# Summing a chunk's messages in pieces on TensorE, with the next chunk's products between them, in a two-layer graph network kernel

**Trace summary.** How to read it: one execution, slowest core, us unless ns; L and a number is a source line. 1 busy time by engine, 2 the same in 40 slices (tenths; PEclk the granted TensorE clock), 3 DMA queues, 4 the chain that set the end, 5 groups by cost and what they waited for, 6 DMA issues and landing times.

```text
span 3830.3 us, 94059 instructions
## 1 busy us (share of the span) xinstructions
PE 2826.9 (74%) x18180; PEld 2525.9 (66%) x18180; DVE 1966.4 (51%) x8392; ACT 1902.2 (50%) x12716; POOL 2832.2 (74%) x3011
## 2 busy tenths in 40 slices
PE   2877787778777867787757777777777777777777
PEld 2776676667676766676656666666666666666666
DVE  7435555555555555555424454445444544454444
ACT  7324444443444344434325566556555655565554
POOL 7677777777777777777657777777777777777775
PEclk9865666565656566666678888888888888888888
DMA  7222223222322232223222222222222222232222
GB/s 206 50 73 71 68 68 76 71 68 68 76 71 68 68 79 68 68 70 77 67 66 68 75 76 72 73 76 75 72 73 76 75 72 74 74 77 72 74 75 62
DMA packets 290704, 286.02 MB, mean 75 GB/s; under 512 B 137115, under 2 KB 235429, under 8 KB 288825
## 3 DMA queue, kind: packets, MB, share of 16 engines
q0 software_dynamic: 95872, 196.34, 20.2%
q1 hardware_dynamic: 179503, 65.68, 7.2%
q10 hardware_dynamic: 14765, 19.20, 1.8%
HBM read 248.89 MB, written 32.06 MB: 73 GB/s over the span
## 4 chain that ended last, share of the span: by engine, by line
POOL 38%; issue 22%; PE 22%; ACT 9%; DVE 5%; ACTq 2%; DMA 1%; DVEq 1%; POOLq 0%; SPq 0%
POOL gath L626 38%; PE psum L1350 11%; ACT columns_act L773 5%; PE psum L1327 4%; PE psum L1355 2%; DVE onehot L1073 2%; ACT gath L875 2%; PE psum L1294 1%; ACTq L769 1%; ACT node_rows_buf L701 1%; PE psum L1323 1%; DVE gath L1092 1%; DVE rel L1067 1%; DMA node_rows_buf<-in_x 0%; ACT deg L722 0%
## 5 line engine op out<-in xcount | busy, mean ns | idle before, releaser
L626 POOL DMA_INDIRECT gath<-a_table,idst x1495 | 1410.8, 944 | 494.4 <-issue 452.2
L626 POOL DMA_INDIRECT gath<-h_table,idst x1437 | 1358.5, 945 | 455.3 <-issue 436.8
L1350 PE MATMUL psum<-onehot,gath 128*128 128x112 f32 x6192 | 1173.0, 368 | 519.3 <-DVE gath L1092 411.7
L1350 PEld LDWEIGHTS psum<-onehot,gath 128*128 128x128 f32 x6192 | 1099.4, 275 | 562.4 <-DVE gath L1092 387.0
L1092 DVE TENSOR_TENSOR gath<-gath,psum 128x1024 f32<-128x1024 f32 (+2 forms) x388 | 454.7, 1172 | 1030.0 <-PE psum L1327 517.1
L773 ACT COPY columns_act<-early_rows 128x1 f32 x5376 | 537.5, 187 | 334.1 <-issue 333.9
L773 ACT COPY columns_act<-node_rows_buf 128x1 f32 x5888 | 587.8, 187 | 225.9 <-issue 223.0
L1323 PE MATMUL psum<-w_rbf_s,feats 6*128 6x128 f32 x3064 | 463.0, 361 | 6.0 <-ACT columns_act L773 4.3
L1115 DVE COPY columns_dve<-node_rows_buf 128x1 f32 x2944 | 347.1, 154 | 210.8 <-issue 210.8
L1073 DVE TENSOR_TENSOR onehot<-rel,psum 128x896 f32<-128x896 f32 x392 | 425.4, 1085 | 38.5 <-issue 22.6
L1323 PEld LDWEIGHTS psum<-w_rbf_s,feats 6*128 6x128 f32 x3064 | 416.7, 256 | 38.6 <-issue 31.6
(11 more groups left out here) (151 smaller groups left out, 1998.1 us busy)
## 6 DMA issues: line engine op xcount, KB each, us to landing
gath<-a_table,idst POOLq DMA_INDIRECT x1495
gath<-h_table,idst POOLq DMA_INDIRECT x1437
early_rows<-in_ef SPq DMA_DIRECT2D x195, 64.0 KB
win_b<-b_table SPq DMA_DIRECT2D x196, 56.0 KB
feats<-in_rbf SPq DMA_DIRECT2D x382, 12.0 KB
idst<-in_ids SPq DMA_DIRECT2D x382, 8.0 KB
node_rows_buf<-in_x ACTq DMA_DIRECT2D x5, 1120.0 KB
h_table<-node_rows_buf ACTq DMA_DIRECT2D x5, 1120.0 KB
```

The costliest lines, as they stand in the source:

```text
L626: pool.indirect_dma_start(out=gath[0:rows, r, t, :], out_offset=None, in_=table, in_offset=bass.IndirectOffsetOnAxis(ap=idst[0:rows, r, t: ...
L1350: last = nc.tensor.matmul(ps_sum, messages[:, t, :], onehot[0:rows, r % 2, t, :], start=(t == 0), stop=(t == k - 1))
```

**Starting point.**

| | before |
|---|---|
| measured, median of 3 runs (lowest to highest) | 3831.04 us (3827.08 to 3834.67) |
| profiled execution: its time, its span | 3832.11 us, 3830.3 us |
| GpSimd (POOL) busy | 2832.2 us, 74% |
| TensorE (PE) busy | 2826.9 us, 74% |
| VectorE (DVE), ScalarE (ACT) busy | 1966.4 us (51%), 1902.2 us (50%) |
| gathers of layer 0 and of layer 1 | 1437 and 1495 in the loops, 0.945 and 0.944 us each, mostly 0.30 us apart |
| granted TensorE clock, 200 to 1900 us and 2100 to 3800 us | 0.61 to 0.62 and 0.86 |

**Task.**

```python
# inputs: x [12500, 128], src and dst [200000], edge_attr_16, edge_attr_6 (f32)
h = relu(layernorm(x))
# layer 0
x_edge = h[src] * (edge_attr_6 @ W_rbf.T)
s = zeros_like(h).at[dst].add(x_edge)
x = x + silu(s @ W1.T + b1) @ W2.T + b2
h = relu(layernorm(x))
# layer 1
m = silu(concat([h[src], h[dst], edge_attr_16]) @ W1 + b1) @ W2 + b2
agg = segment_sum(m, dst)
x = x + silu(concat([h, agg]) @ W3 + b3) @ W4 + b4 + h
```

**Change tried.** TensorE no longer sums a chunk in one run. In layer 0 it sums 4 tiles, projects the sum of the chunk before, makes the next chunk's products, and sums the other 4. In layer 1 it sums 3 tiles, turns the next one-hot matrix, projects, sums 2 more tiles, makes the next products, and sums the last 3 and the counts. Layer 1's sums alternate between two PSUM banks, and ScalarE copies the sum of the chunk before after the silu of this one; its column fills of a step are no longer split around that copy. At the layer change the sync engine loads the index numbers of layer 1's first four chunks without waiting for the block of x that layer 1 adds its result to; that load goes after them. The block's bias product goes ahead of the wait for its input, in both layers. In the last chunks of layer 0 one block product and the load of ScalarE's silu table come earlier.

```diff
--- before.py
+++ after.py
@@ -75,6 +75,8 @@
 PLAIN_OCTETS = ((1, 2), ())
 FIRST_FILLED = (3, 1)
 TURN_STEPS = 5
+SUMMED_AHEAD0 = (4, 4)
+SUMMED_AHEAD1 = (3, 5)
 TURNS = NODE_TILES // BT
 COLUMN_NAMES = ("act0", "act1", "dve0")
 LOT = 16
@@ -210,8 +212,14 @@
 
         ps_pre = psum[:, 0:2, :].rearrange("p a (k f) -> p (a k) f", f=HID)
         ps_oht = psum[:, 2, :].bitcast(BF16)
-        ps_sum = psum[:, 3, 0:WINDOW]
-        ps_deg = psum[0:1, 3, 256:256 + WINDOW]
+        def ps_sum(layer, r):
+
+            return psum[:, 5 if layer and r % 2 else 3, 0:WINDOW]
+
+        def ps_deg(r):
+
+            return psum[0:1, 5 if r % 2 else 3, 256:256 + WINDOW]
+
         ps_proj = psum[:, 4, 0:WINDOW]
         ps_m2t, ps_m23, ps_mb23 = psum[:, 4, 0:HID], psum[:, 5, 0:HID], psum[0:1, 5, HID:2 * HID]
 
@@ -552,8 +560,13 @@
                             for r in range(RING):
                                 load_chunk(layer, q, (1, 0), r, slot_used=OCTET)
                     else:
-                        for s in range(OCTET):
-                            load_chunk(layer, q, s // RING, s % RING)
+                        for r in range(RING):
+                            load_chunk(layer, q, 0, r)
+                        with sp.If(q < 1):
+                            sp.wait_ge(xh_stored, done(32 * BLOCKS))
+                            load_block(x_block[:, :], xh_table, 0, xh_in)
+                        for r in range(RING):
+                            load_chunk(layer, q, 1, r)
 
                     def load_step(p, s):
                         load_chunk(layer, q, group(s, p), s % RING)
@@ -589,8 +602,6 @@
 
             edge_sweeps(0, store_first, load_first)
             sp.wait_ge(zeros_stored, 16)
-            sp.wait_ge(xh_stored, done(32 * BLOCKS))
-            load_block(x_block[:, :], xh_table, 0, xh_in)
             edge_sweeps(1, store_second, load_second)
             sp.wait_ge(out_stored, done(32 * BLOCKS))
             sp.wait_ge(weights_loaded, 16 * N_WEIGHTS)
@@ -716,11 +727,11 @@
                                                     bias=edge_nmr[:, pair % 2, n:n + 1], scale=edge_rstd[:, pair % 2, n:n + 1])
                     last.then_inc(edge_h_ready, 1)
 
-            def copy_sums(layer, g):
+            def copy_sums(layer, g, r):
                 act.wait_ge(summed[layer], RING + g + 1)
                 if layer == 1:
-                    nc.scalar.copy(deg[:, :], ps_deg)
-                nc.scalar.copy(sums[:, :], ps_sum).then_inc(sums_copied[layer], 1)
+                    nc.scalar.copy(deg[:, :], ps_deg(r))
+                nc.scalar.copy(sums[:, :], ps_sum(layer, r)).then_inc(sums_copied[layer], 1)
 
 
             def silu_block(j, layer, bias):
@@ -804,14 +815,14 @@
             normalise_edges(0)
             normalise_piece(4)
             normalise_edges(1)
-            copy_sums(0, 0)
-            copy_sums(0, 1)
+            copy_sums(0, 0, 0)
+            copy_sums(0, 1, 1)
             for pair in range(2, RING):
                 normalise_edges(pair)
-                copy_sums(0, 2 * pair - 2)
-                copy_sums(0, 2 * pair - 1)
-            copy_sums(0, OCTET - 2)
-            copy_sums(0, OCTET - 1)
+                copy_sums(0, 2 * pair - 2, 0)
+                copy_sums(0, 2 * pair - 1, 1)
+            copy_sums(0, OCTET - 2, 0)
+            copy_sums(0, OCTET - 1, 1)
             act.wait_ge(m2_turned, 1)
             nc.scalar.copy(m2_t[:, :], ps_m2t).then_inc(m2_turned_copied, 1)
             act.wait_ge(m23_done, 1)
@@ -823,10 +834,10 @@
             with act.Fori(0, n_sweeps) as q:
                 with act.If(q > 0):
                     for s in range(OCTET):
-                        copy_sums(0, q * N_CHUNKS + s)
+                        copy_sums(0, q * N_CHUNKS + s, s)
                 def octet(p):
                     for s in range(OCTET):
-                        copy_sums(0, q * N_CHUNKS + p * OCTET + s)
+                        copy_sums(0, q * N_CHUNKS + p * OCTET + s, s)
                         if isinstance(p, int):
                             for g in turns(p, s):
                                 place_nodes(q, g)
@@ -848,13 +859,13 @@
                     act.wait_ge(acc_added[0], done(q * N_CHUNKS + OCTETS * OCTET - LAST_LEAD))
                     block_part0(2, BLOCKS - LEFT)
                 for r in range(RING):
-                    copy_sums(0, q * N_CHUNKS + OCTETS * OCTET + r)
+                    if r == RING - 1:
+                        nc.scalar.activation(warm[:, :], b1_s[0:1, 0:1], ACT.Silu)
+                    copy_sums(0, q * N_CHUNKS + OCTETS * OCTET + r, r)
                     for last_r, s in ((0, 5), (2, 8), (2, 7)):
                         if r == last_r:
                             with act.If(early > 0):
                                 block_part0(s, BLOCKS - LEFT)
-
-            nc.scalar.activation(warm[:, :], b1_s[0:1, 0:1], ACT.Silu)
 
             act.wait_ge(acc_added[0], done(n_sweeps * N_CHUNKS))
             with act.Fori(early * (BLOCKS - 1), BLOCKS) as j:
@@ -875,21 +886,20 @@
                 nc.scalar.activation(gath[0:rows, r, 0:k, :], gath[0:rows, r, 0:k, :], ACT.Silu
                                      ).then_inc(messages_ready, 1)
 
-            def step(q, i, r, fills=()):
+            def step(q, i, r, fills=(), first=False):
                 g = q * N_CHUNKS + RING * number(i) + r
                 silu_messages(q, i, r)
+                if not first:
+                    copy_sums(1, g - 1, r + 1)
                 if following(i, r):
                     copy_turned(q, *following(i, r))
-                for name, first, end in fills:
-                    fill_columns(1, q, i[0], name, first, first + LOT)
-                copy_sums(1, g)
-                for name, first, end in fills:
-                    fill_columns(1, q, i[0], name, first + LOT, end)
+                for name, lo, end in fills:
+                    fill_columns(1, q, i[0], name, lo, end)
 
             with act.Fori(0, n_sweeps) as q:
                 copy_turned(q, 0, 0)
                 for s in range(OCTET):
-                    step(q, s // RING, s % RING)
+                    step(q, s // RING, s % RING, first=(s == 0))
                 with act.Fori(1, OCTETS) as p:
                     for s in range(OCTET):
                         step(q, group(s, p), s % RING, ACT_FILLS[1].get(s, ()))
@@ -904,6 +914,7 @@
                     silu_block(BLOCKS - LEFT, 1, {})
                 for r in range(RING):
                     step(q, LAST, r)
+                copy_sums(1, (q + 1) * N_CHUNKS - 1, RING - 1)
             act.wait_ge(acc_added[1], done(n_sweeps * N_CHUNKS))
             with act.Fori(early * (BLOCKS - 1), BLOCKS) as j:
                 silu_block(j, 1, {})
@@ -1334,25 +1345,29 @@
                         last = nc.tensor.transpose(ps_col[:, n, :], columns[name][:, :], ident[:, :])
                 last.then_inc(products_ready[layer], 1)
 
-            def sum_messages(layer, q, i, r, early_h=False):
+            def sum_messages(layer, q, i, r, first, end, early_h=False):
 
                 k, rows = shape_of(i, r)
                 g = q * N_CHUNKS + RING * number(i) + r
 
-                pe.wait_ge(sums_copied[layer], done(g))
-                pe.wait_ge(onehot_ready[layer], g + 1)
-                if layer:
-                    pe.wait_ge(messages_ready, g + 1)
-                else:
-                    pe.wait_ge(mixed[0], done(g + 1))
+                if first == 0:
+                    if layer == 0:
+                        pe.wait_ge(sums_copied[0], done(g))
+                    pe.wait_ge(onehot_ready[layer], g + 1)
+                    if layer:
+                        pe.wait_ge(messages_ready, g + 1)
+                    else:
+                        pe.wait_ge(mixed[0], done(g + 1))
                 messages = gath_of(g) if early_h else gath[0:rows, r, :, :]
-                for t in range(k):
-                    last = nc.tensor.matmul(ps_sum, messages[:, t, :], onehot[0:rows, r % 2, t, :],
+                for t in range(first, min(end, k)):
+                    last = nc.tensor.matmul(ps_sum(layer, r), messages[:, t, :], onehot[0:rows, r % 2, t, :],
                                             start=(t == 0), stop=(t == k - 1))
+                if end < k:
+                    return
                 if layer == 1:
                     oh = onehot[0:rows, r % 2, 0:k, :].bitcast(BF16)
                     for t in range(k):
-                        last = nc.tensor.matmul(ps_deg, ones_h[0:rows, :], oh[:, t, 1:2 * WINDOW:2],
+                        last = nc.tensor.matmul(ps_deg(r), ones_h[0:rows, :], oh[:, t, 1:2 * WINDOW:2],
                                                  start=(t == 0), stop=(t == k - 1))
                 last.then_inc(summed[layer], 1)
 
@@ -1378,10 +1393,11 @@
                                                ident[0:ROWS, 0:ROWS])
                 last.then_inc(nodes_turned, 1)
 
```

(26 more changed lines are left out.)

**Forecast.** The prediction took GpSimd's gather stream to bound both layers; about 6 us at the layer change and 8 us at the end of layer 1 made 14 us, 3831 to 3817 us, 80% range 3808 to 3829.

**Effect.** New time over old: 1.0956, so slower.

The changed kernel takes 4199.35 us (median of 4 runs, 4192.07 to 4206.67) against 3832.86 us before (median of 4): the ratio is 1.0956, 95% interval 1.0929 to 1.0983. It is 9.6% slower. The profiled execution has a span of 4200.8 us.

A forecast was written before the change was run, and what follows sets the result against it.

The forecast's parts named there:

- the middle of the layers costs nothing: Middle of both layers: shorter sums or earlier products beside GpSimd's gather stream give nothing back; no gain counted.
- The other side: Layer 1: ScalarE's copy and fills start about 1 us later; 24 octets add 24 us, 3841 us; slower 0.09.
- The terms of the sum: Layer change about 6 us, end of layer 1 about 8 us; together 14 us less.
- the end of layer 1: After the last gather: split sums save 6 us over four chunks, last bias product 2 us; about 8 us.
- the index load and the bias product: Layer change: index numbers go out about 3.3 us earlier, bias product ahead of its wait saves 1.3 us.
- the other 1.5 us: Layer change: products ahead of a sum's second half, earlier table load and block product save an estimated 1.5 us.

**Why the prediction was wrong.**

The prediction said 3817 us, 14 us faster; the changed kernel took 4199.35 us, 366 us slower than before (ratio 1.0956, 1.0929 to 1.0983).

**The main cause.** TensorE's new order releases three results later than before: the projection of the chunk before now follows this chunk's first piece, the sum's end follows the next chunk's products, and the turn of the next one-hot matrix follows the first piece. ScalarE and VectorE wait for these in the midst of their own programs, and behind those waits stand their column fills, up to 5 us of VectorE's time and up to 10 us of ScalarE's in a step, which later chunks need (a few tiles of edges are not gathered by GpSimd but filled column by column by these two engines). With nothing changed but the order on those engines (fills ahead of the add on VectorE, fills ahead of the sum's copy on ScalarE in layer 0) and the turn put back ahead of the first piece, the kernel took 3837.54 us: 362 of the 366 us came back, while the pieces, the late projection, the late sums, the two banks and ScalarE's unsplit fills remained. The steps of layer 1 show it: in one, VectorE's add idled 3.75 us for the projection where before it had not idled, and the third step of an octet (8 chunks), in which VectorE fills 32 columns, grew from 9.6 to 12.3 us from mix to mix on average.

**The step that failed: the middle of the layers costs nothing.** The prediction took GpSimd's unbroken stream (a gather every 1.25 us) to bound both layers, and concluded that what TensorE, VectorE and ScalarE do beside it can't move the end. The stream was the bound, but the loop beside it had little in reserve. In layer 1 VectorE's mixes already waited almost always for TensorE's products and hardly ever for gathered rows. The first two lines are the waits of 2300 to 3700 us before the change (total us, times, longest); the third is the wait for rows in the kernel with the reordered fills, whose loop has room again:

```profile
DVE gath L1092 <- PE psum L1327: 413.8, 100, 6.6
DVE gath L1092 <- DMA gath<-a_table,idst: 11.2, 2, 6.0
...
DVE gath L1103 <- DMA gath<-a_table,idst: 132.9, 48, 4.9
```

That the loop was almost as long as the stream is read from these waits; it was not measured apart. Some 2.6 more us in a filling step made it the longer one: 1280 gathers fell to 1152 in 1600 us of layer 0, 1122 to 1028 in 1400 us of layer 1, and GpSimd's waits for index numbers, which a finished sum releases, rose from 60.7 to 476.8 us. The prediction argued that earlier products give nothing; it didn't ask what later projections take. In layer 0 the same reading is less sharp: before the change the mixes waited for rows 39 times from 340 to 1800 us, 96 us in all, and afterwards never. There the loop had more room, and the change took all of it.

**The other side was named, and mis-sized.** The prediction's strongest way to be slower was ScalarE's copy and unsplit fills starting 1 us later in layer 1, at 1 us an octet beyond the gathers' 76 us, hence 3841 us. That hold is real: putting the turn first cut ScalarE's waits for it (2300 to 3700 us; the upper line is the changed kernel's, the lower that of the kernel with the turn first and ScalarE's fills of layer 0 moved):

```profile
ACT early_rows L881 <- PE psum L1305: 220.0, 130, 2.4
...
ACT early_rows L881 <- PE psum L1305: 94.7, 104, 1.3
```

But alone it gave layer 1 only 10 gathers of the 94 lost, because VectorE was the tighter hold; freeing VectorE alone gave 58, and both together all 94. VectorE's add was not looked at, and an octet of layer 1 took 82.2 us (from 2604.43 to 2686.61; 83.6 us in the mean of 16), 6 us and more beyond the gathers and not 1.

**Layer 0 was left out.** The downside had no term for it, yet 215 of the 370 us of span lie ahead of layer 1's first gather (10 of them in one wait for index numbers near the start, of which more below). There ScalarE copies a sum, then fills, and the products of chunks 4 and 6 of an octet wait for the filled columns. The late last piece delays the copy. With the whole sum put ahead of the products layer 0 came back from 1152 to 1249 gathers (1280 before). This is not because the late sums release the ring's four buffers late: with both engines' fills moved and the sums as late as ever, it came back in full (1282).

**The terms of the sum.** The forecast of 14 us was added up from gains at the layer change and at the end. They were near the mark and too small to matter. At the end of layer 1, 8 us were forecast and 7.6 came (27.8 to 20.2 us from the last gather's end), with the last mix 6.3 us behind the last gather and not 12.7. At the layer change the index load and the bias product were put at 4.6 us, and 3.3 came (25.0 to 21.7 us from the last add to the first gather; the load went out 3.0 us earlier, the stretch from the last add to the end of the block product was 1.0 us shorter, and the load itself took 0.7 us more); the other 1.5 us forecast there were not measured apart; the hole grew all the same, from 39.1 to 45.2 us, as TensorE reached layer 0's end later. With the layer change's parts and the earlier bias product alone, and the steps of before, the kernel took 3824.08 us, ratio 0.9982 (0.9967 to 0.9996).

**Not the clock, and not the pieces themselves.** TensorE's mean granted clock fell from 0.62 to 0.57 in layer 0 and from 0.86 to 0.78 in layer 1, and the next chunk's products took longer (0.40 us each in the mean, not 0.36, in layer 0; 0.35, not 0.29, in layer 1). In the kernel with the reordered fills layer 0 still had 0.57 and products of 0.40 us and gathered at the full rate, so the clock is no cause of its own there. In layer 1 it had 0.84, so the same argument doesn't apply; but there the clock doesn't rank the kernels: with the projection put first it was 0.84 with 1060 gathers, with VectorE's fills moved 0.80 with 1086.

The Trainium skill, PSUM — Partial Sum Buffer, Engine vs sequencer instructions, says that the queues of ScalarE and VectorE are strict first in, first out. By that rule the fills can't pass the waiting add, though they need nothing of it; the trace agrees, with VectorE idle for 3.75 us ahead of the add and the fills starting 1.25 us after the add began. The Trainium skill, Perfetto Trace Analysis, Optimization Strategy, advises to find the gaps on the engine that one is optimizing for, and the semaphore that is waited for there. In this trace that leads to GpSimd's gaps (476.8 us) and an index load as their releaser; the holds themselves lay two engines away, and only the chain through a step and the runs named them.

What stays open: the reordered kernel is still 0.21% (0.10 to 0.31%) slower than before although both layers gather at the old rate. Its first gather of layer 1 starts 17 us later (1953.8 against 1936.42 us) and its tail is 12 us shorter (15.9 against 27.8 us). Of the 17 us, 15 are lost near the start, in GpSimd's first long wait for index numbers. The lines are those of the kernel before, then of the one with nothing but the layer change's parts and the bias product, of the changed one, and of the one with the reordered fills:

```profile
141.14 0.94 POOL L626 DMA_INDIRECT gath<-h_table,idst  x1 [17.64 <-DMA idst<-in_ids]
...
149.87 0.94 POOL L629 DMA_INDIRECT gath<-h_table,idst  x1 [26.47 <-DMA idst<-in_ids]
...
151.69 0.94 POOL L637 DMA_INDIRECT gath<-h_table,idst  x1 [27.63 <-DMA idst<-in_ids]
...
155.98 0.94 POOL L637 DMA_INDIRECT gath<-h_table,idst  x1 [31.60 <-DMA idst<-in_ids]
```

The second of these has the steps of before, so most of that loss isn't due to the new order of the steps. Each line is of one execution; what makes the wait longer, and whether it varies from one execution to the next, stays open. Neither was it tried which of VectorE's waits in layer 0 matters in which chunk of the octet.

**What to carry to other kernels.**

When work is put between two others on one engine, list what that engine now delivers later, and for each find what stands behind the wait for it in the consumer's program, not only what uses the data. An engine that is 50% busy has no slack at that place if independent work stands behind the wait; move that work ahead of the wait first, and reorder the producer then. And before a stream is called the bound of everything beside it, read how the loop beside it waits: when it waits for compute and hardly ever for the stream's data, as layer 1 did here, take its reserve to be small. The opposite reading is no all-clear: layer 0's loop still waited for rows, and it lost a tenth of its gathers all the same.

**What the runs showed that was not expected.**

Two holds on two engines were far from additive: in layer 0 (1600 us of it) freeing VectorE alone gave 7 gathers, ScalarE alone 57, both 130. Making the sum whole again ahead of the products, a step back towards the kernel before, made layer 1 worse than the full change (918 gathers against 1028). And in the kernel with the reordered fills TensorE ran layer 0 at a mean granted clock of 0.57 against 0.62 with the same number of gathers, busy for 1314.96 us of 1600 where 1229.48 us had done the same work, without any loss of time.
